# One-hots of picked edge columns: one compare per slot against a constant, in place of a compare of two tensors

## The edit

`pick` is laid out with the slot outermost and the three picked columns inside it. One `tensor_scalar` per slot j compares all three columns of `own_slot` (128x384, f16) with the constant j, so 25 instructions replace 12. The constant tensor `slot_id` and its `iota` go. All one-hots of the next iteration are now formed in quarter 3, between its four running-maximum instructions (6, 6, 6 and 7 of them), where before column 0 was formed in quarter 1, column 1 in quarter 2 and column 2 in quarter 3. One count of `s_pick` per iteration tells TensorE that all are ready, and it waits for it in quarter 0.

```diff
-        pick = lent_columns(PICKS * J * P // 2).bitcast(F16).rearrange("p (a j e) -> p a j e", a=PICKS, j=J)
-        slot_id = lent_columns(J * P // 2).bitcast(F16).rearrange("p (j e) -> p j e", j=J)
+        pick = lent_columns(PICKS * J * P // 2).bitcast(F16).rearrange("p (j a e) -> p j a e", a=PICKS, j=J)
...
-            pool.iota(slot_id, [[1, J], [0, P]], base=0, channel_multiplier=0, allow_small_or_imprecise_dtypes=True)
...
-                            pe.wait_ge(s_pick, it * PICKS + (PICKS * n * (NCH + 1) + q + 1))
+                            if q == 0:
+                                pe.wait_ge(s_pick, it + (n * (NCH + 1) + 1))
                             pe.wait_ge(s_picked, it * PICKS + (PICKS * n * NCH + q + 1))
                             for j in range(J):
-                                mm = pe.matmul(PS[6][:, 0:2 * D], pick[:, q, j, :],
+                                mm = pe.matmul(PS[6][:, 0:2 * D], pick[:, j, q, :],
                                                parts[:, j, :, :].rearrange("p k d -> p (k d)"),
                                                start=(j == 0), stop=(j == J - 1))
...
-                own(n * (NCH + 1) + 1, PICKS * n * (NCH + 1) if n else None)
+                own(n * (NCH + 1) + 1, n * (NCH + 1) if n else None)
...
-                            own(it + (n * (NCH + 1) + 2), it * PICKS + PICKS * (n * (NCH + 1) + 1))
+                            own(it + (n * (NCH + 1) + 2), it + (n * (NCH + 1) + 1))
...
-                def one_hots(a, first, last):
-
-                    return dve.tensor_tensor(
-                        pick[:, a, first:last, :],
-                        own_slot[:, a * P:(a + 1) * P].unsqueeze(1).to_broadcast([P, last - first, P]),
-                        slot_id[:, first:last, :], ALU.is_equal)
+                def one_hots(first, last):
+
+                    for j in range(first, last):
+                        hot = dve.tensor_scalar(pick[:, j, :, :].rearrange("p a e -> p (a e)"), own_slot, float(j), None,
+                                                ALU.is_equal)
+                    return hot
...
-                for a in range(PICKS):
-                    one_hots(a, 0, J).then_inc(s_pick, 1)
+                one_hots(0, J).then_inc(s_pick, 1)
...
-                            a = q - (NQ - PICKS)
-                            if a == 0 and i == 0:
-                                dve.wait_ge(s_own, it + (n * (NCH + 1) + 2))
-                            if a >= 0:
-                                piece = one_hots(a, i * J // Q, (i + 1) * J // Q)
+                            if q == NQ - 1:
+                                if i == 0:
+                                    dve.wait_ge(s_own, it + (n * (NCH + 1) + 2))
+                                piece = one_hots(i * J // Q, (i + 1) * J // Q)
                                 if i == Q - 1:
                                     piece.then_inc(s_pick, 1)
```

## The computation

```python
def _egnn_conv(x, src, dst, edge_attr, W_msg, W_edge, W_root, b):
    msg = x[src] @ W_msg + edge_attr @ W_edge
    agg = jax.ops.segment_max(msg, dst, num_segments=x.shape[0])
    agg = jnp.where(jnp.isneginf(agg), 0.0, agg)
    return agg + x @ W_root + b
c1 = jax.nn.leaky_relu(_egnn_conv(X, src, dst, edge_attr, W1_msg, W1_edge, W1_root, b1))
c2 = jax.nn.leaky_relu(_egnn_conv(c1, src, dst, edge_attr, W2_msg, W2_edge, W2_root, b2))
```

## Where the time went without the edit

| | |
|---|---|
| median of three runs | 1651.95 us (1650.6 to 1653.11) |
| span of the profiled execution | 1646.4 us |
| POOL busy | 778.7 us (47%) |
| PE busy | 1183.1 us (72%) |
| DVE busy | 1076.0 us (65%) |
| one-hots in the loops (L1002), busy | 258.6 + 96.8 us in 624 instructions |
| indirect gathers (L447) | 676, mean 1015 ns |

### Its profile

The page is one execution under the profiler, slowest core; times in us unless marked ns, Lnnn a source line. Parts: engine busy times, 40 slices in busy tenths (PEclk is TensorE's granted clock), DMA queues, the critical chain, the costliest instruction groups (busy, mean ns, idle before and its releaser), DMA issues.

```text
span 1646.4 us, 31457 instructions
## 1 busy us (share of the span) xinstructions
PE 1183.1 (72%) x9933; PEld 954.7 (58%) x9933; DVE 1076.0 (65%) x2630; ACT 426.9 (26%) x1175; POOL 778.7 (47%) x780
## 2 busy tenths in 40 slices
PE   0057679957878777787656777676776707998998
PEld 0046669845656555565434555454554507998988
DVE  7699963557676776767626776767677666474332
ACT  0599963232121121212123111212112100001111
POOL 4300000017777777777556777777777751000000
PEclk9999999968998989889857999999999958998999
DMA  5700003003333333333222333333333341000000
GB/s 130 231 16 1 1 14 146 13 30 90 94 96 101 101 98 100 92 101 101 86 52 75 102 101 100 89 102 101 102 101 96 91 141 33 1 2 1 1 7 25
DMA packets 61818, 121.96 MB, mean 74 GB/s; under 512 B 18228, under 2 KB 34085, under 8 KB 61221
## 3 DMA queue, kind: packets, MB, share of 16 engines
q1 hardware_dynamic: 36558, 79.11, 14.6%
q0 software_dynamic: 25200, 42.02, 11.6%
HBM read 70.65 MB, written 57.22 MB: 78 GB/s over the span
## 4 chain that ended last, share of the span: by engine, by line
POOL 30%; issue 29%; PE 25%; DVE 6%; ACT 5%; DMA 3%; ACTq 1%; POOLq 0%; DVEq 0%; SPq 0%
POOL HL L447 28%; PE psall L614 16%; ACT weights L871 4%; PE psall L644 4%; POOL A L447 2%; PE psall L699 2%; PE psall L631 2%; DMA HL<-y_d,idx_ring 1%; PE psall L545 1%; DVE G L937 1%; PE psall L689 1%; ACT A L881 1%; DMA A<-dst_rows,row_i 1%; ACT XT L784 1%; DMA run_d<-G 0%
## 5 line engine op out<-in xcount | busy, mean ns | idle before, releaser
L447 POOL DMA_INDIRECT HL<-y_d,idx_ring x676 | 686.5, 1015 | 248.9 <-issue 201.7
L699 PEld LDWEIGHTS psall<-A 128*128 128x128 f16 x3900 | 351.4, 103 | 118.2 <-DVE A L1002 35.1
L699 PE MATMUL psall<-A 128*128 128x192 f16 x3900 | 380.0, 259 | 37.4 <-DVE HL L1054 37.4
L1002 DVE TENSOR_TENSOR A<-A 128x768 f16<-128x768 f16 (+2 forms) x630 | 366.0, 582 | 0.1
L614 PE MATMUL psall<-HL,A 128*128 128x192 f16 x3125 | 270.1, 251 | 54.9 <-DMA A<-lent_d 38.4
L614 PEld LDWEIGHTS psall<-HL,A 128*128 128x128 f16 x3125 | 268.5, 139 | 55.8 <-DMA A<-lent_d 38.7
L1040 DVE SCALAR_TENSOR_TENSOR G<-G,reset,psall 128x96 f32<-128x96 f32 x416 | 129.9, 312 | 164.2 <-PE psall L689 140.7
L689 PE MATMUL psall<-HL,ident 128*128 128x384 f32 x208 | 106.3, 597 | 150.4 <-DMA HL<-y_d,idx_ring 150.4
L685 PE MATMUL psall<-weights,HL 128*128 128x384 f32 x416 | 176.6, 507 | 17.1 <-ACT HL L833 17.1
L689 PEld LDWEIGHTS psall<-HL,ident 128*128 128x128 f32 x208 | 36.5, 208 | 206.0 <-DMA HL<-y_d,idx_ring 199.2
L968 DVE TENSOR_REDUCE G<-psall 128x96 f32<-128x192 f32 x125 | 43.6, 356 | 162.6 <-PE psall L614 161.6
(11 more groups left out here) (193 smaller groups left out, 1143.0 us busy)
## 6 DMA issues: line engine op xcount, KB each, us to landing
run_d<-G SPq DMA_DIRECT2D x104, 384.0 KB
HL<-ea_d SPq DMA_DIRECT2D x104, 128.0 KB
HL<-y_d,idx_ring POOLq DMA_INDIRECT x676
ea_d<-in_edge_attr SPq DMA_DIRECT2D x1, 6640.6 KB, 23.3
lent_d<-A SPq DMA_DIRECT2D x1, 4800.0 KB, 18.0
A<-lent_d SPq DMA_DIRECT2D x5, 960.0 KB, 4.8
y_d<-G SPq DMA_DIRECT2D x10, 240.0 KB, 2.0
X<-in_x SPq DMA_DIRECT2D x2, 1050.0 KB
```

What stands on the lines that cost most here:

```text
L447: return pool.indirect_dma_start(out=dest, out_offset=None, in_=table, in_offset=bass.IndirectOffsetOnAxis(ap=index, axis=0))
L699: mm = pe.matmul(PS[6][:, 0:2 * D], pick[:, q, j, :], parts[:, j, :, :].rearrange("p k d -> p (k d)"), start=(j == 0), stop=(j == J - 1))
L1002: return dve.tensor_tensor(pick[:, a, first:last, :], own_slot[:, a * P:(a + 1) * P].unsqueeze(1).to_broadcast([P, last - first, P]), slot ...
```

## Timing with the edit

The edit cost 6.6% of the run time.

The changed kernel took 1760.86 us (median of 4 runs, 1760.5 to 1761.18) against 1651.36 us: ratio 1.066, 95% interval 1.065 to 1.068, or 109.5 us slower. The profiled execution has a span of 1758.7 us against 1646.4.

A forecast was written before the change was run, and what follows sets the result against it. It took a ring of waits through quarter 3 and the picks, not POOL's 17.1 us, as the bound: 17.3 us plus about 2.2 for the clock, 19.5 per iteration, 125 us over 52, hence 1775 us (1705 to 1850).

The forecast's parts named there:

- the ring: In the edge loops, quarter 3 waits for pick 2 and the next pick 0 for quarter 3: 17.3 us at full clock.
- its sum: One-hots and maxima 5.3, latency 0.2, three picks 2.25 each, matmuls 2.2, reduction and matmul 1.0, product and additions 1.8 us.
- the clock: TensorE idles some 5 us per iteration, so its clock falls at every pick 0: about 2.2 us more with the matmuls behind.
- the iteration of 19.5 us: One edge-loop iteration after the change: 17.3 us at full clock, about 2.2 us more for TensorE's low clock.
- the forecast of 125 us: Slowdown over 52 iterations of the edge loops: (19.5 - 17.1) x 52 = 125 us.
- The pace of 17.1 us: POOL never waits in the edge loops: 13 gathers of 1015 ns with 0.30 us of issue, 13 x 1.315 = 17.1 us.

## Review

### Why the prediction was right, and what it missed

**The main cause.** The change made the kernel 109.5 us slower because all one-hots of the next iteration were moved into quarter 3 behind a single count. TensorE cannot begin pick 0 (the 25 matmuls of the first picked column) before the last of them, and VectorE cannot begin the next quarter 3 before pick 2: a ring in which TensorE idles 4.9 us (254.1 us over 52 iterations), and after which its clock is low for pick 0. The iteration went from 17.0 to 19.1 us, and 52 x 2.1 = 109 us. With this placement and count alone, and the old compare kept, the kernel took 1827.5 us; with the new compare alone, in the old places, 1619.7 us. With the placement kept but TensorE told of each of four pieces of the one-hots, it took 1632.2 us. So the placement behind one count is the cause, the placement without it costs little, and the new compare is a gain.

**Right: the ring; its sum partly by luck.** The prediction added it up as 17.3 us at full clock. With TensorE kept busy by 42 added matmuls per iteration, the ring ran at full clock and took 17.05 us. But terms of the sum were off and cancelled. Quarter 3 was put at 5.3 us and took 5.93, since a compare took 0.188 us only in the first group of six, 0.198 in the next two, and was put at 0.18. The matmuls between pick 0 and pick 1 were put at 2.2 us and took 1.92; the reduction and matmul ahead of pick 2 were put at 1.0 us and took 0.59. When TensorE was released by pieces of the one-hots, so that pick 0 overlaps them, the kernel took 1632.2 us with VectorE's work unchanged.

**Right: the clock, in size too.** Before, one idle stretch of 2.73 us was followed by a granted clock of 0.50 and a pick of 4.21 us; the prediction put 2.2 us on each iteration for the same thing. That one stretch was thin evidence: in the same kernel two matmuls behind 2.94 us of idle time took 0.91 us, not 1.65 us, with the clock at 1.00. After the change the waits were longer, and the step held: pick 0 took 3.52 to 4.18 us in 51 of 52 iterations and 2.23 us in one, behind an idle time of 1.44 us. One behind 5.08 us took 4.18 us, in a stretch with a mean clock of 0.58. With the 42 added matmuls per iteration the kernel took 1657.8 us in place of 1760.9, so the low clock is worth 103 of the 109.5 us: 2.0 us per iteration. The Trainium skill ("TensorE: Matmul & The Clock Gate", Part 1: The HAM clock gate) says that TensorE runs at 1.2 GHz after idling and at 2.4 GHz when busy. The trace agrees: the 25 matmuls of one pick took 4.18 us at the lower level and 2.23 us at the higher.

**A little too long: the iteration of 19.5 us.** It was forecast 0.4 us above the 19.1 measured. The ring at full clock was 0.25 us shorter than its sum, and the picks together lost (437.2 - 347.6) / 52 = 1.7 us per iteration to the clock, not the 1.95 us of a whole pick 0 at the lower level: 31 of the 52 took the whole 4.18 us, 20 took 3.52 to 3.89. Over 52 iterations 0.4 us are 20 us, and the forecast of 125 us was 15.5 us above the 109.5 measured.

**A misread row.** The prediction gave the stretch of the kernel before from 663.25 to 681.28 us as one iteration of 13 gathers in 18.0 us; it holds 14 gathers. The pace of 17.1 us, from the mean gather, was the right one (17.04 measured) and the one that the sum used.

**Wrong: that the form of the compare does not matter while VectorE is off the path.** The prediction said that VectorE time saved is worth nothing, and took the gather of 1015 ns, hence 17.1 us per iteration, as a floor that the change could not move. The floor moved. In the kernel before, gathers were stretched by the compare of two tensors. The following rows of the timeline before show it: the first and second gather begin inside a compare and take 1.22 and 1.09 us, the third begins when none runs and takes 0.94 us. The two stretched ones end 0.82 and 0.83 us after the compare in which they began. Counted over the whole trace of before, the 375 gathers that begin while no compare runs have a mean of 945 ns, the 301 that begin inside one have a mean of 1103 ns.

```profile
612.86 0.55 DVE L1002 TENSOR_TENSOR A<-A 128x768 f16<-128x768 f16 x1
613.01 1.22 POOL L447 DMA_INDIRECT HL<-y_d,idx_ring  x1 [0.30 <-issue]
...
614.25 0.55 DVE L1002 TENSOR_TENSOR A<-A 128x768 f16<-128x768 f16 x1
614.54 1.09 POOL L447 DMA_INDIRECT HL<-y_d,idx_ring  x1 [0.30 <-issue]
...
614.95 0.62 DVE L1002 TENSOR_TENSOR A<-A 128x896 f16<-128x896 f16 x1
...
615.93 0.94 POOL L447 DMA_INDIRECT HL<-y_d,idx_ring  x1 [0.30 <-issue]
```

With the compare against a constant the gathers took 945 ns in the changed kernel and 957 ns with the new compare in the old places, where the iteration took 16.3 us and the kernel 1619.7 us. In the changed kernel the 208 gathers that begin inside a compare have a mean of 944 ns. With three of the old compares back to back, one gather took 1.80 us. The Trainium skill ("SBUF — State Buffer", Who interferes with whom) says that a VectorE instruction with two SBUF inputs contends with a GpSimd instruction that reads SBUF. By that rule, a gather, which reads its index tile, waits for the old compare; the trace agrees in that the gather is the longer when it begins inside one. That the index read is the part that waits is not shown here. The miss hardly moved the forecast, since in the changed kernel the ring, not POOL, sets the pace. It does change what the placement is worth: against 1619.7 us for the same kind of compare spread over three quarters, it costs 141 us: 103 for the clock and 38 for a ring of 17.05 us where the gathers allow 16.3. That the ring of 17.05 us agreed with the old pace of 17.04 us is an accident.

### What to carry to other kernels

Count a ring, not only an engine: when work that was spread over an iteration is gathered at one place and signalled once, add up everything from that signal back to the point that frees it, and compare it with the pace of the engine that bounds the loop. If it is too long, signal the work in pieces: that alone took 129 us off here. A long wait of TensorE may also have to be charged with slower matmuls behind it; here they cost 103 us of a slowdown of 109.5. And when VectorE is off the critical path, ask still whether the form of its instructions stretches those of the engine that is on it.

### What the runs showed that was not expected

- The old compare lengthened gathers by up to 0.86 us (1.80 against 0.94 us, with three compares in a row), and replacing it gave 32 us, although VectorE then worked 108 us more.
- Work without use paid off: 2,184 added matmuls made the changed kernel 103 us faster, though at 1657.8 us it is still no faster than before.
- The compare of 128x384 with a constant has a mean of 272 ns, that of 128x128 a mean of 212 ns: 60 ns for 256 columns more, 0.23 ns a column. The two-tensor compare took 553 ns for 768 and 621 ns for 896 columns, 0.53 ns a column. The gathers were not stretched by the former: in one quarter 3 of the changed kernel all five gathers that begin between 642.03 and 647.03 take 0.94 or 0.95 us.
- Idle time alone did not decide the clock. In the kernel with TensorE released by pieces, TensorE stood idle for 2.80 us and its next 18 matmuls took 1.87 us, 0.10 us each, with the granted clock at 1.00. The kernel before had its clock at 0.50 after 2.73 us of idle time, and at 1.00 after 2.94 us in its second loop, where the pick behind took 2.23 us:

```profile
1170.63 0.91 PE L689 MATMUL psall<-HL,ident 128*128 128x384 f32 x2 [2.94 <-DMA HL<-y_d,idx_ring]
1171.38 2.23 PE L699 MATMUL psall<-A 128*128 128x192 f16 x25
```

  What else decides it is not shown here.
